# When the first two x sub-blocks are loaded beside the W_q and W_k pieces

**Profiler page.** The page is one execution under the profiler, slowest core; times in us unless marked ns, Lnnn a source line. Parts: engine busy times, 40 slices in busy tenths (PEclk is TensorE's granted clock), DMA queues, the critical chain, the costliest instruction groups (busy, mean ns, idle before and its releaser), DMA issues.

```text
span 2601.8 us, 41242 instructions; the slowest of 8 cores (2598.6 to 2601.8 us)
## 1 busy us (share of the span) xinstructions
PE 2551.1 (98%) x12486; PEld 1170.7 (45%) x12486; DVE 1661.9 (64%) x2284; ACT 1258.3 (48%) x1811; POOL 81.6 (3%) x123
## 2 busy tenths in 40 slices
PE   5999999999999999999999999999999999999998
PEld 2444444444444444444444444444444444444443
DVE  2555456777777775667667657657657657657544
ACT  2355554454444453653653653653653653653542
POOL 1000000000000000000000000000000000000000
PEclk8999999999999999999999999999999999999999
DMA  9565544565555522334434433423423423423322
GB/s 184 131 186 181 165 160 128 144 163 142 142 154 155 130 64 75 115 94 136 128 94 132 132 93 128 137 87 128 143 87 128 143 87 124 147 87 121 118 87 93
DMA packets 108420, 329.96 MB, mean 127 GB/s; under 512 B 8626, under 2 KB 25266, under 8 KB 100018
## 3 DMA queue, kind: packets, MB, share of 16 engines
q1 hardware_dynamic: 80706, 235.06, 29.7%
q0 software_dynamic: 27504, 92.28, 13.4%
HBM read 272.78 MB, written 65.01 MB: 130 GB/s over the span
## 4 chain that ended last, share of the span: by engine, by line
PE 95%; DMA 1%; DVE 1%; issue 1%; ACT 1%; POOL 0%; DVEq 0%; ACTq 0%; POOLq 0%
PE pb L594 28%; PE pv L563 13%; PE pb L521 9%; PE pb L458 8%; PE psm L563 8%; PE stsq L563 8%; PE pb L493 8%; PE pb L469 8%; DMA prep<-wk_n 1%; PE pv L508 1%; PE pv L480 1%; PE pb L424 1%; DVE ff L971 0%; DVE ffold L981 0%; DMA xr<-xmid 0%
## 5 line engine op out<-in xcount | busy, mean ns | idle before, releaser
L594 PE MATMUL pb<-hop,wur 128*128 128x512 bf16 x3584 | 788.6, 379 | 1.4 <-DVE acc L1219 1.3
L594 PEld LDWEIGHTS pb<-hop,wur 128*128 128x128 fp8e4 x3584 | 350.3, 98 | 425.8 <-issue 8.3
L563 PE MATMUL pv<-xop,wur 128*128 128x512 f16 x1536 | 386.2, 379 | 1.2 <-DVE t L1158 0.2
L563 PE MATMUL psm<-xop,wur 128*128 128x512 f16 x1024 | 262.6, 379 | 1.3 <-ACT t L873 1.1
L563 PE MATMUL stsq<-xop,wur 128*128 128x512 f16 x1024 | 262.8, 379 | 0.0
L493 PE MATMUL pb<-xns,wgs 128*128 128x512 bf16 x1024 | 240.9, 381 | 0.0
L563 PEld LDWEIGHTS pv<-xop,wur 128*128 128x128 fp8e4 x1536 | 146.2, 97 | 189.2 <-issue 21.1
L458 PE MATMUL pb<-xns,wa 128*128 128x512 bf16 x1024 | 225.3, 381 | 1.8 <-ACT wa L733 0.9
L521 PE MATMUL pb<-qs,wos 128*128 128x512 bf16 x1024 | 226.4, 379 | 0.2 <-DVE qs L1115 0.2
L469 PE MATMUL pb<-wvs,xns 128*128 128x512 bf16 x1024 | 223.6, 379 | 0.0
L1181 DVE TENSOR_TENSOR hop<-hop,h 128x512 bf16<-128x512 bf16 x128 | 54.4, 425 | 220.3 <-ACT h L816 220.3
(11 more groups left out here) (126 smaller groups left out, 2907.0 us busy)
## 6 DMA issues: line engine op xcount, KB each, us to landing
wur<-wq SPq DMA_DIRECT2D x256, 448.0 KB, 4.1
stg<-wu_t SPq DMA_DIRECT2D x64, 1024.0 KB, 6.6
xf<-x_t SPq DMA_DIRECT2D x64, 512.0 KB, 4.8
out_t<-acc POOLq DMA_DIRECT2D x31, 1024.0 KB, 7.2
xmid<-xmo SPq DMA_DIRECT2D x16, 1024.0 KB, 11.3
xr<-xmid POOLq DMA_DIRECT2D x32, 512.0 KB, 6.9
wq<-wt POOLq DMA_DIRECT2D x32, 448.0 KB, 7.5
xb<-xmid POOLq DMA_DIRECT2D x7, 2048.0 KB, 22.4
```

The lines of the kernel that those rows point to most:

```text
L563: mm = e.matmul(bank[:], w[:, OP[P], kc, :], xop[:, OP[P], kc, :], start=(P in (1, 2, 5) and kc == 0), stop=(kc == 3), skip_group_check=True)
L594: mm = e.matmul(bank[:], wur[unit_2(q, k // 4) % RING][:, OP[P], k % 4, :], hop[:, k, OP[P], :], start=(P in (1, 2, 5) and k == 0), stop=( ...
```

**Starting point.**

| what | value |
|---|---|
| time, median of 3 runs | 2675.64 us |
| lowest and highest of the 3 | 2603.89 and 3009.96 us |
| the profiled execution's own time | 2603.64 us |
| its span, slowest core (range over cores) | 2601.8 us (2598.6 to 2601.8) |
| granted TensorE clock, mean over the span | 0.995 to 0.996 |
| TensorE busy | 2551.1 us (98%) |
| VectorE busy | 1661.9 us (64%) |
| ScalarE busy | 1258.3 us (48%) |
| DMA, mean over the span | 127 GB/s |

**Task.**

```python
# x: (32, 2048, 1024) f32, all weights 1024 x 1024 f32, FF = 4096
# x = x + attn(layernorm(x));  x = x + ffn(layernorm(x))
def attn(x, W_q, W_k, W_v, W_g, W_o, log_decay):
    Q = x @ W_q.T
    K = x @ W_k.T
    V = x @ W_v.T
    decay = sigmoid(log_decay[0])
    # chunks of 32 positions, no state carried between chunks
    S = einsum('bncd,bnkd->bnck', Qc, Kc) * mask      # mask = decay ** (i - j), causal
    O = einsum('bnck,bnkd->bncd', S, Vc)
    gate = sigmoid(x @ W_g.T)
    return gate * O @ W_o.T + x
def ffn(x, W1, b1, W2, b2):
    h = gelu(x @ ternary(W1).T + b1)
    return h @ ternary(W2).T + b2
```

**Patch.** Two waits are added on SyncE. The first x sub-block is no longer issued at the start but when the first two pairs of W_q and W_k pieces have landed (`s_wqk[1]` counts the second pair). The second x sub-block waits, beside the fourth pair as before, for the four loads of the first x sub-block. Nothing else differs.

```diff
                 src = bass.AP(x_t, j * SUB + 2 * c * 128 * T, [[T, 128], [128 * T, 2], [1, SUB]])
                 e.dma_start(xf[j % 2][:, 2 * c:2 * c + 2, :], src).then_inc(s_x[j % 2], 16)
 
+            e.wait_ge(s_wqk[1], 32)
             for c in range(4):
                 load_x(0, c)
 
             e.wait_ge(s_wqk[3], 32)
+            e.wait_ge(s_x[0], 64)
             for c in range(4):
                 load_x(1, c)
```

**Estimate beforehand.** The prediction took the start-up to be bound first by the weight transfers, then by TensorE. It summed 2603.6 + 5 (group 6 late) + 1.5 (lower clock) to 2610 us, with a range of 2599 to 2680 us.

**Effect.** New time over old: 1.0036, so close to no change.

| | before | changed |
|---|---|---|
| median of 8 runs | 2603.65 us | 2613.27 us |
| lowest | 2602.4 us | 2612.08 us |
| the profiled execution's own time | 2603.64 us | 2614.15 us |

The changed kernel took 1.0036 times the kernel before, 95% interval 1.0025 to 1.0047; by the medians it was 9.6 us slower. Two of the eight executions of the kernel before (2675.64 and 3009.96 us) and three of the changed one (2792.42 to 3133.69 us) were slow ones, with a lower mean granted clock on the cores of one or both dies, and the ratio leaves them out.

The account below looks back on a forecast made before the run.

Parts of the forecast that it names:

- The path: Start-up: weight pairs land sooner, x later, so ScalarE's squares and copies come late and TensorE's group 6 starts 5 us late.
- both terms of the sum: Start-up losses added to 2603.6 us: 5 us for group 6 starting late, 1.5 us for a lower clock behind the gap.
- The delay of group 6: TensorE's group 6 in the weight product begins at 51.5 instead of about 46.2 us, 5 us late.
- The clock term: The gap before group 6 may keep TensorE's clock low, 1 to 3 us more; 1.5 us in the sum.
- The other terms: Statistics matmuls get folds in time; second x sub-block, W_v, W_g, W_o stay ahead of readers; everything behind the start unchanged.
- The other side: Start-up: x lands by 39 us, the weight product ends about 4 us sooner, 2599 us; no separate chance given.
- The strongest rival: x lands in 20 us against two pairs, TensorE starts third pair at 30 not 38 us: 2599 us; no separate chance.

**Why the prediction came out as it did.**

The loss comes from one thing: the first x sub-block is issued 17 us later and lands 12.6 us later (48.2 instead of 35.6 us, mean of the cores), so TensorE stands still and then runs at a lower clock. It makes the product of W_q and W_k in 16 groups of matmuls, numbered from 0, and group 6 is the first that needs a PSUM bank emptied by ScalarE. ScalarE squares x before it empties any. Group 6 therefore began 7.1 us later in the mean. With only the wait that delays the first x sub-block the kernel took 1.0036 times the kernel before, the ratio of the whole change, and with only the wait ahead of the second x sub-block 1.0001. With the first x sub-block issued behind the first weight pair instead of the second, x landed at 43.6 us and no standstill for a copy was left; eleven of twelve executions then lay between 2606.45 and 2609.28 us, their median 2.7 us over that of the kernel before on that chip.

**The path was named rightly.** The prediction said that the weight pairs would land sooner, that x would land too late, that ScalarE's squares stand ahead of the copies which free the PSUM banks, and that TensorE's group 6 would start late for it, with a lower clock behind the gap. The trace of the slowest core shows each link: ScalarE idle for 19.68 us until x has landed at 49.9, squares for 3.7 us, a copy, and TensorE idle for 11.74 us before group 6; the granted clock fell from 0.99 to 0.50 during that standstill. One link the prediction left unexplained: it had x complete at 36 us and the squares at 39.9 in the kernel before. They were not waiting for x but for the third weight pair, through a small matmul, VectorE's mask and one activation. By the means of the cores, x could therefore come about 3 us later without holding up the squares, and 2.4 us more before group 6 felt it (an estimate; no run tried such a delay). With the squares moved behind six copies the first sub-block's matmuls began at 67.3 instead of 73.7 us and the ratio fell to 1.0018.

**The step that failed is the size of both terms of the sum.** The delay of group 6 was put at 5 us (47 + 3.7 + 0.6 is 51.3, not the 51.5 us that was written, and 51.3 less 46.2 is 5.1). It was 7.1 us in the mean of the cores (45.50 to 52.63), and 8.2 us from slowest core to slowest core (46.14 to 54.32). Of the 2 us that were missing, 1.3 are the landing of x: the second pair, which releases it, landed at 20.7 and not 19 us, and from the first of the four issues to the last landing it took 27.6 us, about as estimated, so that the squares began at 48.3 instead of 47 us in the mean and at 50.0 on the slowest core. The other 0.7 is the point of reference: the prediction read group 6 at 46.2 us on one core of the kernel before, while the mean was 45.5.

The clock term was put at 1.5 us and was 2.24 us in the mean (21.03 against 18.79 us from group 6 to the first sub-block), 3.0 us on the slowest core (11.63 against 8.63 us for forty matmuls). It was a guess, though rows of the kernel before gave the price of one matmul: one of 512 columns followed its neighbour by 0.43 us at the lower clock and by 0.22 at the full one, so each dozen at the lower clock costs 2.5 us. How many would run at it no row of the kernel before gave. That this term is the clock was shown by 34 unread matmuls put into the standstill: on the four cores that then came back at full clock, group 6 to the first sub-block took 18.79 us, as in the kernel before. The Trainium skill, in "TensorE: Matmul & The Clock Gate", Part 1: The HAM clock gate, gives 426.7 and 215.7 ns from start to start for the two levels of the clock. The trace agrees. Together the two terms are 9.4 us at the first sub-block (7.13 + 2.24), and the medians differ by 9.6 us; the prediction had 6.5.

**The other terms held.** Nothing behind the start changed: from the first sub-block's matmuls to the end it took 2536.3 us, 2536.9 before. Behind the fourth weight pair TensorE waited for no transfer. One reading of the transfers was off at no price: the third weight pair was to land only somewhat sooner and released TensorE at 28.3 instead of 37.2 us, 9 us sooner, in the mean.

**The forecast itself said little of this.** It put 0.96 on "within 2%", which a shift of 0.36% meets, but its range reached from 2599, a small gain, to 2680 us, for which nothing in the mechanism stood. That upper end came from two of three times of the kernel before, not from the change; six of the eight executions of that kernel lie within 2602.4 to 2604.0 us, so a shift of 9.6 us is plain to see. Held against the median of 2675.64 us that was known then, 2610 would even read as a gain; the sum started from 2603.6 and so forecast a loss. The central value, 2610 us, lay 3.3 us under the median of 2613.27.

**The other side did not come about.** The strongest rival was a product that ends about 4 us sooner, with x landed 20 us after its issue and TensorE at the third pair by 30 us. The second half came true (28.3 us), the first did not: the last of the four loads took 25.9 us in the mean (24.8 to 27.0), though x had only two weight pairs beside it at first. Behind them W_v was already in GpSimd's queue, and the DMA engines stayed full (share 1.03 to 1.05 in all three stretches read between 3 and 50 us on the slowest core). In the kernel before the same load took 29.9 us in the mean and that of the second x sub-block 27.2. The Trainium skill, in "DMA: Bandwidth & Descriptors", Queues, rings and completion order, says that each DMA engine goes round between the queues that have work for it; by that rule x gets a share beside GpSimd's queue whenever it is issued, and not the engines to itself. These durations agree, though no run tested the rule.

**What stays open.** Whether the changed order can be made as fast as the old one was not found. With x behind the first pair the ratio was 1.0020 with an interval from 0.9994 to 1.0045, about 1.0010 without one execution of 2640.84 us. It was then the fourth weight pair, at 44.7 us, that TensorE waited for.

**What to carry to other kernels.**

When the DMA engines are full, a wait that puts one load behind another gives no bandwidth; it only chooses who lands first, so compare the slack of both consumers. Here TensorE got its third weight pair 9 us sooner and had no use for it, since an operand of ScalarE's queue, standing ahead of the copies that free its banks, landed 12.6 us later. Ask of every delayed operand what stands behind its first reader on that engine, and price a standstill of TensorE with the slower matmuls behind it too.

**What the runs showed of the hardware.**

A short standstill may or may not cost the clock. In the changed kernel the granted clock of one core fell from 0.99 to 0.50 of full in a standstill of 11.74 us. With 34 unread matmuls put ahead of group 6 to shorten it, standstills of 1.2 to 3.7 us were left on eight cores: after 3.57 us one core took 8.79 us for forty matmuls, after 3.65 us another 11.60, and after 2.33 us a third 10.48. The length alone did not decide. And of the 9.4 us by which the first sub-block came late, 2.2 us were not waiting at all but the price of matmuls at half the rate behind the wait.
